# Low key parts on VectorE, queries spread by one and three groups, x ahead of the tables, another order of units and fewer warm-up matmuls at the end

### What is the reference?

```python
# T = 2048 tokens, C = 128, 16 heads of D = 8
def attention(x):
    q = x @ Wq.T + bq; k = x @ Wk.T + bk; v = x @ Wv.T + bv      # split into heads
    q = q * cos + rotate_half(q) * sin
    k = k * cos + rotate_half(k) * sin
    scores = q @ k.T / sqrt(D) + causal                          # -inf above the diagonal
    return softmax(scores) @ v @ Wo.T + bo

def ffn(x):                                                      # 128 -> 512 -> 512 -> 512 -> 128
    h = silu(tlin(x, w1, s1)) * tlin(x, w2, s2)
    h = gelu(tlin(h, h1)); h = gelu(tlin(h, h2))
    return tlin(h, w3, s3)

x = x + layernorm(attention(layernorm(x)))
x = x + layernorm(ffn(layernorm(x)))
```

### Which lines change?

- `klow`, the subtraction that gives the low part of a chunk of keys, is done by VectorE for all four chunks, by GpSimd for none.
- Minus the mean times the reciprocal deviation (`nmr`) becomes a step of its own ahead of `centre`, and ScalarE's `normal` waits for this step only. VectorE normalises 2 of the 4 tiles of a chunk where it did 1.
- The queries of a block are spread in a step for group 0 and a step for groups 1 to 3, where it was two and two. ScalarE then copies all groups of a step in four instructions, one for each head.
- Group 3's keys are moved in one piece of 2048 tokens at the end; groups 1 and 2 are moved in halves as before.
- The load of chunk 2 of x stands ahead of the first tables, that of chunk 3 ahead of the second tables.
- The units run in another order; the first three have j = 0.
- The planner has other landing times, durations, urgencies and slacks.
- The last two TensorE steps of the planned part (`turn2`) get as many dummy matmuls as the planned gap ahead of each holds, where the one for j = 0 had 14.
- In the last layer norm the statistics of both blocks come before the first block's final sum.

```diff
--- before.py
+++ after.py
@@ -46,7 +46,7 @@
...
 
-ORDER = [(0, 0), (2, 0), (0, 1), (1, 1), (1, 0), (2, 1), (3, 1), (3, 0)]
+ORDER = [(0, 0), (1, 0), (2, 0), (1, 1), (2, 1), (3, 1), (0, 1), (3, 0)]
 UNITS = len(ORDER)
...
@@ -81,15 +81,18 @@
...
 
+def part_of(g):
+    return [n for n, groups in enumerate(TOGETHER) if g in groups][0]
+
+
 def units_of(j):
...
 
-SPREADS = [(1, 0, T // 2), (2, 0, T // 2), (3, 0, T // 2), (1, T // 2, T // 2), (2, T // 2, T // 2), (3, T // 2, T // 2)]
-VECTOR_TILES = 1
-VECTOR_LOWS = ()
-VECTOR_SUMS = (0, 1, 2, 3)
-BATCH = 5
+SPREADS = [(1, 0, T // 2), (2, 0, T // 2), (1, T // 2, T // 2), (2, T // 2, T // 2), (3, 0, T)]
+VECTOR_TILES = 2
+TOGETHER = ((0,), (1, 2, 3))
+BATCH = 6
 HELD = 4
...
@@ -109,22 +112,24 @@
...
 
-    landed = {("x", 0): 4.5, ("keys", 0): 6.4, ("x", 1): 9.0, ("tables", 0): 11.2, ("x", 2): 12.0, ("pack", 0): 13.8,
-              ("tables", 1): 16.0, ("x", 3): 17.0, ("tables", 2): 19.2, ("tables", 3): 20.8, ("mask", 0): 17.3,
-              ("weights", 0): 64.0, ("w3", 0): 68.0, ("zero", False): 2.0, ("zero", True): 2.7}
+    landed = {("x", 0): 5.5, ("keys", 0): 6.7, ("x", 1): 8.5, ("x", 2): 10.2, ("cos", 0): 11.4, ("sin", 0): 12.4, ("x", 3): 13.8,
+              ("pack", 0): 14.9, ("cos", 1): 16.0, ("sin", 1): 16.9, ("mask", 0): 17.3, ("cos", 2): 18.4, ("sin", 2): 19.4,
+              ("cos", 3): 20.4, ("sin", 3): 21.2, ("weights", 0): 62.0, ("w3", 0): 66.0, ("zero", False): 2.0,
+              ("zero", True): 2.7}
     for k in range(NCH):
         add("dve", 1.4, 0.09, ("moments", k), ("x", k))
-        add("pool", 0.95, 0.08, ("root", k), ("moments", k))
-        add("dve", 0.08 + 0.26 * VECTOR_TILES, 0.08, ("centre", k), ("root", k))
-        add("act", 0.02 + 0.37 * (TPC - VECTOR_TILES), 0.13, ("normal", k), ("root", k))
+        add("pool", 1.02, 0.08, ("root", k), ("moments", k))
+        add("dve", 0.1, 0.06, ("nmr", k), ("root", k))
+        add("dve", 0.02 + 0.26 * VECTOR_TILES, 0.08, ("centre", k), ("root", k))
+        add("act", 0.02 + 0.38 * (TPC - VECTOR_TILES), 0.13, ("normal", k), ("nmr", k))
         add("pe", 0.6, 0.15, ("turn", k), ("normal", k), ("centre", k), ("keys", 0), banks=1)
...
             add("pe", 0.88, 0.15, ("kproj", k, a), ("xt", k), banks=1)
-            add("dve", 0.66, 0.09, ("kturn", k, a), ("kproj", k, a), ("tables", k))
-        add(*(("dve", 0.6, 0.09) if k in VECTOR_SUMS else ("pool", 1.2, 0.08)), ("ksum", k), ("kturn", k, 0), ("kturn", k, 1))
+            add("dve", 0.66, 0.09, ("kturn", k, a), ("kproj", k, a), (("cos", "sin")[a], k))
+        add("dve", 0.61, 0.09, ("ksum", k), ("kturn", k, 0), ("kturn", k, 1))
         add("act", 0.5, 0.13, ("khigh", k), ("ksum", k))
-        add(*(("dve", 0.6, 0.09) if k in VECTOR_LOWS else ("pool", 1.2, 0.08)), ("klow", k), ("khigh", k))
+        add("dve", 0.61, 0.09, ("klow", k), ("khigh", k))
         add("pe", 0.45, 0.2, ("kspread", k), ("klow", k), ("selects", 0), banks=1)
...
@@ -135,8 +140,8 @@
...
         for n in range(2):
-            add("pe", 0.45, 0.2, ("qspread", j, n), ("qturn", j), ("selects", 1), banks=1)
-            add("act", 1.5, 0.13, ("qset", j, n), ("qspread", j, n))
+            add("pe", 0.22 * len(TOGETHER[n]), 0.2, ("qspread", j, n), ("qturn", j), ("selects", 1), banks=1)
+            add("act", 0.64 + 0.4 * len(TOGETHER[n]), 0.13, ("qset", j, n), ("qspread", j, n))
     for n, (g, at, size) in enumerate(SPREADS):
...
@@ -145,7 +150,7 @@
...
             free = keys - DIAG * masked_piece(t, k, keys)
-            add("pe", keys / 2400 + 0.03, 0.2, ("max", u, t, k, keys), ("qset", j, g // 2), *there,
+            add("pe", keys / 2400 + 0.03, 0.2, ("max", u, t, k, keys), ("qset", j, part_of(g)), *there,
                 banks=(keys + CH - 1) // CH)
...
@@ -187,8 +192,10 @@
...
             stage = 0
+        elif kind in ("nmr", "root"):
+            stage = 0.1
         elif kind in ("max", "reduce"):
-            stage = 1.0 + 0.01 * key[1] if key[1] > 0 else 1.0
+            stage = 1.0 + 0.01 * key[1] if key[1] > 2 else 0.4
         elif kind in ("st", "exp", "pv"):
...
@@ -198,10 +205,10 @@
...
         elif kind in ("vproj", "vset") or kind in ("qspread", "qset") and key[1:] != (0, 0):
-            stage = 2.5
-        elif key[1] > 1 and kind in ("moments", "root", "centre", "normal", "turn", "xt", "kproj", "kturn", "ksum", "khigh",
+            stage = 0.95
+        elif key[1] > 1 and kind in ("moments", "centre", "normal", "turn", "xt", "kproj", "kturn", "ksum", "khigh",
                                       "klow", "kspread", "kset"):
-            stage = 1.3
+            stage = 0.9
         urgency[key] = (stage, rank)
...
@@ -279,17 +286,17 @@
...
         if engine != "pe":
-            return first(found, 0.1)
+            return first(found, 0.05)
         soon = min(at for at, _ in found)
...
         if not others:
-            return first(found, 0.05)
+            return first(found, 0.1)
         if ready and summable(soon) >= BATCH:
             return ready[0]
-        other = first(others, 0.05)
+        other = first(others, 0.1)
         return ready[0] if ready and other[0] > ready[0][0] + 0.05 else other
...
@@ -321,7 +328,8 @@
...
     _at = STARTS[_e] + 0.4 if _e[0] == "max" else ENDS[_e] - 0.15
-FILLERS["turn2", 0] = 14
+for _e, _before in ((ORDERS["pe"][-2], ORDERS["pe"][-3]), (ORDERS["pe"][-1], ORDERS["pe"][-2])):
+    FILLERS[_e] = max(0, int((STARTS[_e] - ENDS[_before] - 0.5) / 0.43))
 NTH = {}
...
@@ -482,11 +490,11 @@
...
             load_x(1)
+            load_x(2)
             load_tables(0)
-            load_x(2)
+            load_x(3)
             sp.dma_start(pack[:, KEYS_PACKED:], pack_in[:, KEYS_PACKED:]).then_inc(pack_loaded, 16)
             load_tables(1)
-            load_x(3)
             sp.dma_start(mask[:, :], mask_in).then_inc(mask_loaded, 16)
...
@@ -582,15 +590,15 @@
...
                 claim("qspread", j, n)
-                for i in range(2):
+                for i, g in enumerate(TOGETHER[n]):
                     for part, q in enumerate((Qhigh, Qlow)):
-                        last = nc.tensor.matmul(PS[:, bank("qspread", j, n), i * P:(i + 1) * P], qsel[:, part, 2 * n + i, :],
+                        last = nc.tensor.matmul(PS[:, bank("qspread", j, n), i * P:(i + 1) * P], qsel[:, part, g, :],
                                                 q[:, j * P:(j + 1) * P], start=(part == 0), stop=(part == 1))
...
                 g, j = ORDER[u]
-                pe.wait_ge(q_set, nth("qset", j, g // 2))
+                pe.wait_ge(q_set, nth("qset", j, part_of(g)))
                 if g == 0:
...
@@ -722,7 +730,7 @@
...
             def normal(k):
-                act.wait_ge(nmr_done, nth("centre", k))
+                act.wait_ge(nmr_done, nth("nmr", k))
                 for i in range(TPC * k + VECTOR_TILES, TPC * (k + 1)):
...
@@ -766,11 +774,11 @@
...
                 mine = slice(BLOCKS * j, BLOCKS * (j + 1))
-                for i in range(2):
-                    tile = PS[:, bank("qspread", j, n), i * P:(i + 1) * P].rearrange("p (b q) -> p b q", q=STEP)
-                    for head in range(HG):
-                        last = nc.scalar.activation(QB[:, 2 * n + i, mine, head, :], tile, ACT.Copy,
-                                                    scale=const("heads")[:, head:head + 1])
+                groups = TOGETHER[n]
+                tile = PS[:, bank("qspread", j, n), 0:P * len(groups)].rearrange("p (g b q) -> p g b q", q=STEP, b=BLOCKS)
+                for head in range(HG):
+                    last = nc.scalar.activation(QB[:, groups[0]:groups[-1] + 1, mine, head, :], tile, ACT.Copy,
+                                                scale=const("heads")[:, head:head + 1])
                 last.then_inc(q_set, 1)
...
@@ -843,15 +851,6 @@
...
 
-            def ksum(k):
-                pool.wait_ge(k_turned, max(nth("kturn", k, a) for a in range(2)))
-                nc.gpsimd.tensor_tensor(K1[:, chunk(k)], K1[:, chunk(k)], K2[:, chunk(k)], ALU.add).then_inc(k_summed[k], 1)
-
-            def klow(k):
-                pool.wait_ge(k_high, nth("khigh", k))
-                nc.gpsimd.tensor_tensor(Klow[:, chunk(k)], K1[:, chunk(k)], Khigh[:, chunk(k)].bitcast(f32),
-                                        ALU.subtract).then_inc(k_low[k], 1)
-
             def select(s):
...
@@ -891,7 +890,7 @@
...
 
-            does = {"root": root, "ksum": ksum, "klow": klow, "select": select, "whigh": whigh, "wlow": wlow, "wscale": wscale,
+            does = {"root": root, "select": select, "whigh": whigh, "wlow": wlow, "wscale": wscale,
                     "lroot": lroot}
...
@@ -916,11 +915,14 @@
...
 
-            def centre(k):
+            def minus_mean(k):
                 dve.wait_ge(root_done, nth("root", k))
...
                                                op1=ALU.mult).then_inc(nmr_done, 1)
+
+            def centre(k):
+                dve.wait_ge(root_done, nth("root", k))
```

(8 more changed lines are left out.)

### What did one profiled run look like?

One profiled execution on the slowest core, in us unless ns is written; L12 is line 12 of the kernel. 1 busy time (PEld: TensorE's weight loads), 2 busy tenths in 40 slices (PEclk: granted clock), 3 DMA queues, 4 the chain that ended last, 5 costly groups with the idle time before them and its releaser, 6 DMA issues.

```text
span 135.8 us, 3594 instructions; the slowest of 8 cores (133.5 to 135.8 us)
## 1 busy us (share of the span) xinstructions
PE 119.4 (88%) x1271; PEld 83.7 (62%) x1272; DVE 83.5 (62%) x247; ACT 84.3 (62%) x207; POOL 49.9 (37%) x108
## 2 busy tenths in 40 slices
PE   5988799499989899999999999999997297999960
PEld 2334546298655668656766677777675134999960
DVE  5463979909999799997998896010104751623142
ACT  7754656498299774566676767998995000758220
POOL 5032255203006251002396399999672410000011
PEclk9999999959999999999999999999999658999996
DMA  3999960393000674998200000000000000000001
GB/s 81 146 162 318 272 167 0 77 206 69 0 2 0 155 157 93 227 287 286 87 2 0 5 0 7 5 0 0 5 5 0 0 5 0 0 0 0 0 5 39
DMA packets 5618, 9.74 MB, mean 72 GB/s; under 512 B 673, under 2 KB 2210, under 8 KB 5602
## 3 DMA queue, kind: packets, MB, share of 16 engines
q1 hardware_dynamic: 5602, 9.52, 28.6%
HBM read 7.03 MB, written 0.13 MB: 53 GB/s over the span
## 4 chain that ended last, share of the span: by engine, by line
PE 63%; DVE 10%; ACT 8%; POOL 8%; issue 5%; DMA 4%; POOLq 0%; DVEq 0%; ACTq 0%
PE PS L640 12%; PE PS L606 12%; PE PS L625 12%; PE PS L694 8%; PE PS L534 4%; DMA X<-in_x 4%; ACT QB L772 3%; PE PS L686 2%; PE PS L548 2%; DVE K L933 2%; PE PS L566 2%; ACT X L727 2%; POOL h_low L880 2%; DVE stats L909 2%; ACT PR L790 2%
## 5 line engine op out<-in xcount | busy, mean ns | idle before, releaser
L790 ACT ACTIVATE PR<-PS 128x512 f32<-128x512 f32 (+3 forms) x96 | 39.2, 510 | 13.1 <-PE PS L625 12.2
L975 DVE TENSOR_REDUCE mpart<-PS 128x1 f32<-128x1024 f32 (+3 forms) x40 | 35.6, 900 | 3.0 <-PE PS L606 2.7
L859 POOL TENSOR_SCALAR_AFFINE_SELECT PR<-PR 128x64 f32<-128x64 f32 x64 | 15.4, 257 | 33.8 <-ACT PR L790 32.9
L606 PE MATMUL PS<-KP,QB 128*128 128x512 f32 (+1 forms) x80 | 26.7, 414 | 0.6 <-ACT QB L772 0.5
L625 PE MATMUL PS<-QB,KP 128*128 128x512 f32 (+3 forms) x96 | 24.4, 354 | 0.1
L640 PE MATMUL PS<-PR,V 128*9 128x128 f32 (+7 forms) x768 | 21.5, 242 | 0.4 <-ACT PR L790 0.3
L640 PEld LDWEIGHTS PS<-PR,V 128*9 128x9 f32 x768 | 14.0, 90 | 8.0 <-issue 6.2
L625 PEld LDWEIGHTS PS<-QB,KP 128*128 128x128 f32 x96 | 16.1, 188 | 4.3 <-ACT PR L790 1.8
L606 PEld LDWEIGHTS PS<-KP,QB 128*128 128x128 f32 x80 | 13.1, 192 | 5.7 <-issue 3.5
L534 PE MATMUL PS<-warm 128*128 128x512 bf16 x43 | 14.6, 510 | 1.6 <-POOL warm L834 1.4
L982 DVE CUSTOM_DVE_ANT_0 junk<-PS,mask 128x256 bf16<-128x256 f32 x32 | 13.2, 415 | 3.3 <-PE PS L606 3.3
(11 more groups left out here) (117 smaller groups left out, 186.9 us busy)
## 6 DMA issues: line engine op xcount, KB each, us to landing
h<-in_h SPq DMA_DIRECT2D x2, 1024.0 KB, 12.6
KP<-Khigh SPq DMA_DIRECT2D x12, 128.0 KB, 2.3
X<-in_x SPq DMA_DIRECT2D x4, 256.0 KB, 7.1
cos<-in_cos SPq DMA_DIRECT2D x4, 256.0 KB, 7.8
sin<-in_sin SPq DMA_DIRECT2D x4, 256.0 KB, 7.9
KP<-Klow SPq DMA_DIRECT2D x6, 128.0 KB, 2.4
w<-in_w SPq DMA_DIRECT2D x1, 512.0 KB, 5.8
pack<-in_pack SPq DMA_DIRECT2D x1, 460.0 KB, 9.9
```

What stands on the lines that cost most here:

```text
L606: last = nc.tensor.matmul(PS[:, b, 0:cols], QB[:, g, 2 * t:2 * t + 2, :, :].rearrange("p b h i -> p (b h i)"), KP[:, g, k + i * CH:k + i * ...
L790: nc.scalar.activation(PR[:, s % PRING, :, P - n:P].rearrange("p h (b i) -> p b h i", i=STEP), PS[:, bank("st", s), 0:HG * n].rearrange("p ...
L859: nc.gpsimd.affine_select(tile, tile, [[0, HG], [CORES, STEP]], ALU.is_ge, 0.0, base=CORES - 1, channel_multiplier=-1).then_inc(masked, 1)
L975: last = nc.vector.tensor_reduce(mpart[:, u, at, k // PIECE:k // PIECE + 1], tile[:, 0:plain], AX.X, ALU.max)
```

### How long did it take before?

| | before |
|---|---|
| median of 3 runs | 139.46 us (138.81 to 139.55) |
| profiled execution, its own time | 137.53 us |
| span of the profiled core (slowest of 8: 133.5 to 135.8) | 135.8 us |
| PE busy | 119.4 us, 88% of the span |
| DVE busy | 83.5 us, 62% |
| ACT busy | 84.3 us, 62% |
| POOL busy | 49.9 us, 37% |
| chain that ended last | PE 63%, DVE 10%, ACT 8%, POOL 8%, issue 5%, DMA 4% |
| dummy matmuls (L534) | 43, 14.6 us |
| one sum of 128x512 on DVE (L939, in the timeline at 21.77 us) | 0.69 us |

### Did it help?

Change in run time: -4.9%.

| | before | changed |
|---|---|---|
| median | 139.13 us (138.74 to 139.55, 4 runs) | 132.19 us (131.70 to 133.32, 4 runs) |
| ratio | | 0.9512, 95% interval 0.9439 to 0.9585 |
| profiled execution, its own time | 137.53 us | 133.32 us |
| span of its slowest core | 135.8 us | 131.6 us |
| PE, DVE, ACT, POOL busy | 119.4, 83.5, 84.3, 49.9 us | 116.9, 85.1, 80.1, 45.0 us |

The account below looks back on a forecast made before the run. The prediction took TensorE to set the pace of the units, with chains of waits around them; preparation 2.3, tail 1.8 and end 0.6 us sum to 4.7, shaded to 4.2 us: 135.3 us, range 132.8 to 137.9.

Parts of the forecast that it names:

- What paces the units: Units: TensorE sets the pace, busy all 20.00 us from 60 to 80 us; the middle only moves forward by the preparation's gain.
- The term of the preparation: Ahead of the first unit: low key parts, delayed VectorE steps and halved query copy, less added VectorE work and later tables; 2.3 us.
- the low parts: Preparation: low key parts on VectorE at about 0.7 us instead of GpSimd's 1.26; two chunks give back about 1.0 us.
- the delayed steps: Preparation: VectorE's four-column steps for minus the mean, 1.22 us beside GpSimd's low part, give back up to 1 us each.
- the halved copy: Preparation: ScalarE writes one group's queries before the first unit, 1.1 us instead of 2.15 for two groups.
- The end dummies: Tail, ahead of the transposition: about three dummies instead of 13 save 3.1 us, less 1.3 for the clock; 1.8 us booked.
- The sign of each half: Tail: fewer dummies shorten the wait by 3.1 us; up projections at the lower clock take back 1.3 us.
- the 1.3 us taken back for the clock: Tail: with fewer dummies the first up projections may run at the lower clock level, costing 1.3 us.
- The last layer norm: End: second block's statistics no longer behind the first block's sum, so its chain ends about 0.6 us earlier.
- The shading of 0.5 us for the reordering: Whole kernel: the summed gain of 4.7 us was lowered to 4.2 us for the reordering.

### Why the sum fell short of the gain

The forecast was 135.3 us, 4.2 us less than before; measured were 132.19 us, 6.9 us less, and the range's lower bound of 132.8 us was missed by 0.6.

**The main cause is the order of steps in the preparation: VectorE and ScalarE take the last chunk of x early instead of right ahead of the first block's queries, and the first exponent starts 3.75 us earlier (35.75 instead of 39.5 us, median of the cores).** With all parts of the change but the old order of steps and units the kernel took 135.07 us (134.60 and 135.53), 3.4 us less than the kernel before in the same session (138.48); with the new order 132.19, 2.9 us less again. The new order of units isn't part of that: with the new plan and the old order of units the kernel took 130.00 us (129.68 and 130.32), 5.1 us less than with all parts in the old order of steps and the same units. So the order of steps was worth 2.9 to 5.1 us, as far as two executions of either variant tell. In the profiled executions of this last pair the first maxima start at 27.2 and 23.2 us, and the exponents take 61.7 and 61.4 us, so the difference is made ahead of the units. Of the 3.75 us up to the first exponent the parts in the old order already gave 1.4 us (38.1 against 39.5); the new order gave the rest. How much of it comes from the planner's new urgencies and how much from its new durations, landing times and slacks wasn't tried. These two variants also differ in how group 3's keys are moved, which wasn't tried alone either.

Two parts of the change serve the new order. Undoing the queries by one and three groups in it cost about 2 us (134.24, from 133.34 and 135.14). Putting x back behind the tables moved the first maxima by 1.1 us; the time, 132.99 us, is 0.8 us over the changed kernel, within the noise.

How it works is seen on core 4, VectorE (DVE) and ScalarE (ACT), first before, then changed:

```profile
12.67 0.75 DVE L933 SCALAR_TENSOR_TENSOR K<-PS,pack,cos 128x512 f32<-128x512 f32 x1 [2.33 <-PE PS L548]
...
20.02 0.86 DVE L909 BATCH_NORM_STATS2 stats<-X 128x6 f32<-128x128 f32 x4
...
22.01 0.60 DVE L950 SCALAR_TENSOR_TENSOR Q<-PS,pack 128x128 f32<-128x128 f32 x2
...
25.17 1.27 ACT L727 ACTIVATE X<-X,nmr,rstd 128x128 f32<-128x128 f32 x3 [2.42 <-DVE nmr L922]
26.34 0.57 ACT L764 ACTIVATE V<-PS 128x512 f32<-128x512 f32 x1
26.82 2.15 ACT L772 ACTIVATE QB<-PS,pack 128x128 fp32r<-128x128 f32 x8
...
29.12 0.98 PE L606 MATMUL PS<-KP,QB 128*128 128x256 f32 x2
```

```profile
14.18 0.86 DVE L908 BATCH_NORM_STATS2 stats<-X 128x6 f32<-128x128 f32 x4
...
17.35 0.88 ACT L735 ACTIVATE X<-X,nmr,rstd 128x128 f32<-128x128 f32 x2 [0.43 <-DVE nmr L921]
...
18.49 0.60 DVE L952 SCALAR_TENSOR_TENSOR Q<-PS,pack 128x128 f32<-128x128 f32 x2
...
21.84 1.14 ACT L780 ACTIVATE QB<-PS,pack 128x128 fp32r<-128x128 f32 x4
...
23.26 0.51 PE L614 MATMUL PS<-KP,QB 128*128 128x256 f32 x2
...
25.36 2.06 ACT L780 ACTIVATE QB<-PS,pack 128x384 fp32r<-128x384 f32 x4
```

Before, VectorE idles 2.33 us up to 12.67 us, and it takes the statistics of the last chunk of x (`stats`) at 20.02, just ahead of the queries (`Q`). ScalarE then idles 2.42 us for minus the mean of that chunk, and copies the first queries (`QB`) only from 26.82 us on; the first maxima (`PS<-KP,QB`) follow the copies. In the changed kernel VectorE does the statistics of chunk 2 where it idled, those of the last chunk at 14.18 and the queries at 18.49, and the copies start at 21.84. As medians over the cores, the first maxima come 5.3 us earlier: 2.6 us because VectorE reaches the queries earlier, 1.45 us between that and the copies, where ScalarE's wait stood, and 1.2 us in the copies and behind them. About 1.5 us of it is lost again up to the first exponent, 0.85 of them because ScalarE now copies all queries of the second block ahead of it (3.02 us on core 4, where it was 2.18 us for half of them).

The windows of TensorE on core 4, before and then changed, show what else came of it (length, busy PE, PEld, DVE, ACT, POOL, granted clock, DMA share, GB/s):

```profile
24.00:28.00 4.00, 2.28 (x14) 1.79 (x15) 2.74 (x6) 2.83 (x9) 0.26 (x1) 0.96 0.58 130
28.00:32.00 4.00, 4.00 (x18) 3.63 (x18) 1.71 (x6) 4.00 (x13) 1.27 (x1) 0.61 0.61 137
```

```profile
24.00:28.00 4.00, 4.00 (x22) 3.08 (x20) 3.83 (x13) 3.98 (x8) 0.00 (x0) 1.00 0.80 180
28.00:32.00 4.00, 4.00 (x24) 2.76 (x23) 3.93 (x15) 1.32 (x3) 0.00 (x0) 1.00 0.00 0
```

Before, TensorE is busy 2.28 of 4 us and its clock is then granted at 0.61 on average; changed, it is busy throughout at 1.00. The Trainium skill, "TensorE: Matmul & The Clock Gate", section "HAM oscillation — how this bites in real kernels", describes that idle gaps bring TensorE to the lower clock, so that the work behind them starts slow. By that rule the trace of this core agrees: 0.96 in the idle window, 0.61 in the busy one behind it. It wasn't so each time: with all parts in the old order of steps core 4 was busy 2.75 and 2.97 us in the same two windows and kept 1.00. What the clock's fall alone cost is not shown.

Step by step:

- **What paces the units.** The prediction said that TensorE paces them and that the middle only moves forward with the preparation. That held but for 1 us: from the first to the last exponent it took 60.4 us instead of 61.35.
- **The term of the preparation, booked at 2.3 us, is the step that failed.** It gave 3.75 us to the first exponent. The prediction summed the low parts, the delayed steps and the halved copy, and took the order of the preparation as given, though the planner's new urgencies were in the diff. That VectorE would reach the queries 2.6 us earlier, and ScalarE's wait of 2.42 us, were not in the sum at all.
- **The low key parts, part of that term, gave nothing.** The stall was read rightly: beside GpSimd's 1.26 us VectorE's step on four columns took 1.22 us, and 0.16 without it. But each low part then costs VectorE 0.69 us, against 1.06 us of a stall. With the low parts back on GpSimd the changed kernel took 131.85 us, and with them alone on VectorE the kernel before took 138.48 against 138.65. The Trainium skill, "SBUF — State Buffer", section "SBUF: two separate sides", says that a VectorE operation with two SBUF inputs and a GpSimd operation that reads SBUF lock each other out of a shared port pair for the whole instruction. The trace of the changed kernel with the low parts on GpSimd agrees: the step with both inputs in SBUF waited out the 1.26 us, while a step with an input from PSUM, at 16.33 us beside a GpSimd step of 1.38 us, took its usual 0.75.
- **The halved copy of the queries was sized as 1.1 us, once.** The copy measured 1.14 us instead of 2.15, as forecast. It counts for both blocks, since both stand ahead of the first exponent: with eight copies in the new order ScalarE spent 4.24 us on the second block instead of 3.02, and the kernel took about 2 us more (134.24). The same part alone in the old order gained nothing (138.30 against 138.05), since there the copies stand behind the last chunk's normalisation.
- **The end dummies, booked at 1.8 us net, gave nothing that can be told from noise.** The wait to the last transposition fell by 2.45 us, where 3.1 were forecast, but the up projections took 5.1 us instead of 2.9, since most of them ran at the lower clock (0.50 granted from 107 to 109 us on core 4). With the 14 dummies back the kernel took 131.78 us. The sign of each half was forecast; the 1.3 us taken back for the clock should have been 2.2.
- **The last layer norm, booked at 0.6 us, gave 0.65**: the stage took 3.7 us instead of 4.35 in the profiled execution, and 3.7 in every variant of the changed kernel.
- **The shading of 0.5 us for the reordering went the wrong way.** The order of steps was the largest single part of the gain.

So the forecast erred in both directions: 1.8 us for the dummies and 1.0 us for the low parts, of which nothing came, hid part of what the order gave, and that the total came within 0.6 us of the range is luck as much as reading.

The final sum starts 4.9 us earlier in the two profiled executions, and 2 us of the measured 6.9 lie in how executions differ. The median core took 129.3 us in the changed kernel's profiled execution and 127.8 in its four executions, so it isn't the slowest core alone. One thing that differs is the clock: with few dummies the up projections took 2.8 us on some cores and 5.1 on others in the kernel with x behind the tables, with 14 always 2.9. Another is when chunk 0 of x is there, 2.25 us later than on the median core on the slowest core of the changed kernel's profiled execution. What the 2 us consist of stays open.

### What carries over to other kernels?

When a diff changes a planner or a list of instruction orders, read each engine's order up to the first step of the pacing stage, and look for steps ahead of it that the first unit doesn't need and for idle time before them that they could fill: here VectorE's statistics of the last chunk and ScalarE's 2.42 us wait stood ahead of the first queries, and the order was worth more than any change of a duration. A gain on such a chain exists only when nothing else holds the same steps, so a part can be worth about 2 us undone and nothing alone. Dummies removed ahead of a cold TensorE only move the cold stretch onto real work: 2.45 us of waiting saved, 2.2 us given back.

### What was not expected of the hardware?

A step of VectorE on four columns took 1.22 us instead of 0.16 beside a GpSimd subtraction of 1.26 us, and moving that subtraction to VectorE at 0.69 us left the time as it was. TensorE's clock could be lost in the middle of the kernel when ScalarE spent one microsecond more on the queries of each block: on core 4 it was busy 2.77 and 2.88 us in two windows of 4 us, at 1.00 and 0.64 granted, and the next window had 0.50, while with 3.42 and 4.00 us busy it stayed at 1.00. Busy time didn't decide it alone: with the queries' part alone in the kernel before, the same core was busy 2.07 and 2.97 us in two such windows (24 to 32 us) and kept 1.00.
